# Differential attention and a two-expert feed-forward layer on one core: masks contracted over keys, the heavy bias as three bf16 rows, the routing weights' transposes moved ahead, the end interleaved

## Chip, cores and metric

One Trainium2 chip, one core. The metric is the device time of one execution in microseconds (us); for the kernel before it is the median of three runs.

## What is computed

The input X has 8 rows (batch) of 512 tokens with 128 features, all fp32. Two residual blocks follow each other:

```python
x = x + layernorm(attention(layernorm(x)))
x = x + layernorm(ffn(layernorm(x)))
```

Attention has 16 heads with two score matrices each (differential attention), causal, so 32 "combos" of head and score matrix per row:

```python
A1 = where(causal, Q1 @ K1.T * scaling, -inf);  A2 = where(causal, Q2 @ K2.T * scaling, -inf)
attn = softmax(A1) - lam * softmax(A2)
O = attn @ V;  O = O / rms(O) * rms_scale * 0.2;  out = O @ W_o.T
```

The feed-forward part has a light expert (128 to 64 to 128, gelu) for all tokens and a heavy expert (128 to 512 to 128, gelu) for 128 of the 512 tokens of each row. A coordinate descent of 50 iterations on the token scores, and then a top-128, select them:

```python
out = ffn_light(x);  out[selected] += ffn_heavy(x[selected])     # each with its biases b1, b2
```

## The kernel before

Five instruction streams are written out by hand and joined by semaphores: TensorE (PE), VectorE (DVE), ScalarE (ACT), GpSimd (POOL) and the DMA queue of SyncE (SP). Nothing schedules them; the order in the code is the order on the engine. Numbers such as L770 are lines of this kernel.

**Inputs and small weights.** `small_inputs` lists 20 small loads. `w2l` holds in its first part the light second layer with its bias as row 64, in its second part zeros with the heavy bias `b2_h` as row 64. Identity and a causal table of -1e30 above the diagonal are built on POOL; eight DMAs put their halves into `diag_l` (identity) and `diag_r` (causal table).

**Projections.** For each row, Q, K and V are projected, split into bf16 parts, written to DRAM and read back as stacks.

**Attention.** 64 pairs of heads (8 rows x 8 pairs, loop over the rows with the first and the last row unrolled) run through a software pipeline. For pair n the engines do:

- PE: ten score pieces (`scores`, L800), whose exponentials ACT takes (L905); between them twelve *max tiles* of pair n+3 (`max_tile`, L768 to L772), which serve to find the rows' maxima; the value products of pair n-1 in two parts after pieces 3 and 6 (`values`, L817); the transposes of the split maxima of pair n+2 (`max_transpose`, L786) and of the outputs of pair n-2 (`out_transpose`, L833). `PIECE_TILES` and `MAX_TILES` say which tile follows which piece.
- A max tile has one or two combos. A combo is one matmul of scores and two matmuls that add the causal mask to the last 128 columns: the first with the first 64 query rows of the identity as weights over 128 key columns (L770), the second with the other 64 query rows over the last 64 key columns (L772). Combos with odd number live in partitions 64 to 127, those with even number in 0 to 63.
- DVE reduces each max tile (L935) from a ring of three PSUM banks: `max_tile` on PE waits on `s_maxr` until the tile three before it has been reduced. DVE also normalises the output of pair n-2 (`normalise`, L944 to L951) after the second max tile of a pair, behind `out_transpose`.
- ACT, after the eighth exponential of a pair: the copy of the value product (L895), two more exponentials, the copy of the transposed maxima (`rows_copy`, L888). `out_transpose` on PE waits on `s_mtc` for that copy.
- POOL zeroes the masked half of the diagonal blocks of the exponentials (`mask`, L704), joins and squares outputs (L713, L724), splits maxima (L684 to L690).

In the last row DVE also prepares weights: `feed_forward_weights` (L357 to L365) in pair 62, then three rows' head norms (`normed_heads`, L569), then `normalise` of pair 61. POOL norms two rows (L569) after the masks of pair 62. The last products of values wait on POOL's masks.

**Feed-forward part.** Per row b PE runs the first layers (L1311, five matmuls of 512 columns in fp32), transposes the next row (L1268), then `second_layer(b-1)`: the light second layer (L1276), then for each of four token tiles one fp32 matmul for the heavy bias (L1284, weights `hid` part 0, whose row 64 is ones) and four for the heavy second layer (L1288). The coordinate descent (L1464) and the top-128 (L1479, L1480) run on DVE beside it and give `sel` (L1484). After the seventh `second_layer` (row 6) PE transposes `sel` (L1320), then comes `second_layer` of row 7. DVE copies the transposed weights to `wcol` (L1487).

**The end.** On DVE, for each half of the rows: `routed_sum` of its four rows (L1496), `squares` of its odd rows (L1505), a wait for ACT's squares of the even rows (L1130), the variances (L1517). Only then, half by half: Newton step of the inverse root (L156 to L159) and the final pass (L1525), row by row, each row followed by its output DMA. ACT copies the last two rows' second layers (`ff_copy`, L1162), loads the table for logarithm and exponential (L1223), then squares and takes the roots (L1107, L1115).

## Time and profile before

| | us |
|---|---|
| median of 3 runs (816.03 to 817.37) | 817.17 |
| the profiled execution | 817.36 |
| its span | 815.6 |
| busy: PE | 691.4 (85%) |
| busy: DVE | 666.1 (82%) |
| busy: ACT | 523.9 (64%) |
| busy: POOL | 364.7 (45%) |

The span runs from the first to the last instruction; the execution's time is 1.8 us more. Starts in the profile are counted from the span's start. Matmuls overlap, so what counts of a matmul is the distance from its start to that of the next one, not its own length. PE's granted clock has two levels, 2.4 GHz (1.00) and 1.2 GHz (0.50). The pairs of the attention take from 118 to 651 us, the block after them with the output projection and both norms to about 706 us, the coordinate descent to 753 us, the top-128 to 778 us.

### The profile page before, as it was taken

How to read it: one execution, taken by the hardware profiler on the slowest of the kernel's cores; microseconds unless marked ns; L12 is line 12 of the kernel's file. 1: busy time of each engine (PE TensorE's matmuls, PEld its weight loads, DVE VectorE, ACT ScalarE, POOL GpSimd, SP SyncE). 2: the span in 40 equal slices, each digit the busy share in tenths (PEclk: the TensorE clock that was granted, in tenths of full speed). 3: DMA queues.
4: the chain of work that ended last, by engine and by line, in shares of the span. 5: the costliest groups of instructions: out<-in, count | busy, mean ns of one | idle time of the engine just before them, and what ended most of it. 6: DMA issues, size and time to landing. Idle time of an engine off the chain costs nothing. (4 is left out here: it accounts for less than half of the span.)

```text
span 815.6 us, 23439 instructions
## 1 busy us (share of the span) xinstructions
PE 691.4 (85%) x7520; PEld 413.4 (51%) x7520; DVE 666.1 (82%) x1775; ACT 523.9 (64%) x1031; POOL 364.7 (45%) x949
## 2 busy tenths in 40 slices
PE   0877689999999999999999999999998692599980
PEld 0444345555555555555555555555553291177660
DVE  5666678898888888898988898889895459888947
ACT  0545316777777777787777777777776453678642
POOL 4444414555555555565656565656564730000000
PEclk9998757999999999999999999999997996899995
DMA  4699974222222222212221212122100000000003
GB/s 135 221 376 385 336 266 128 66 60 61 59 62 57 63 62 58 64 57 63 57 69 51 69 52 71 49 62 57 52 4 2 1 2 1 0 1 1 1 1 103
DMA packets 67498, 67.03 MB, mean 82 GB/s; under 512 B 10002, under 2 KB 58068, under 8 KB 67412
## 3 DMA queue, kind: packets, MB, share of 16 engines
q1 hardware_dynamic: 67412, 65.84, 25.5%
q8 instruction: 60, 0.98, 0.5%
q14 instruction: 26, 0.21, 0.1%
HBM read 33.17 MB, written 31.72 MB: 80 GB/s over the span
## 5 line engine op out<-in xcount | busy, mean ns | idle before, releaser
L935 DVE TENSOR_REDUCE nmax<-psum 128x1 f32<-128x512 f32 (+3 forms) x768 | 408.2, 593 | 52.6 <-PE psum L772 52.0
L905 ACT ACTIVATE probs<-psum 128x512 f32<-128x512 f32 x640 | 346.8, 597 | 136.9 <-PE psum L800 136.7
L704 POOL TENSOR_SCALAR_AFFINE_SELECT probs<-probs 128x256 f32<-128x256 f32 (+1 forms) x448 | 191.2, 447 | 192.5 <-ACT probs L905 192.4
L768 PE MATMUL psum<-k_st,q_st 48*128 48x512 bf16 (+3 forms) x1024 | 262.9, 310 | 7.2 <-DVE res L394 2.7
L800 PE MATMUL psum<-q_st,k_st 51*128 51x512 bf16 (+3 forms) x1024 | 214.2, 306 | 5.8 <-ACT probs L905 4.8
L770 PE MATMUL psum<-diag_r,diag_l 64*128 64x128 bf16 x1024 | 206.1, 223 | 0.0
L772 PE MATMUL psum<-diag_r,diag_l 64*128 64x64 bf16 x1024 | 184.4, 192 | 0.0
L817 PE MATMUL psum<-probs,v_aug 128*17 128x512 f32 (+3 forms) x2048 | 167.9, 447 | 2.3 <-POOL probs L704 2.3
L772 PEld LDWEIGHTS psum<-diag_r,diag_l 64*128 64x128 bf16 x1024 | 100.4, 98 | 42.1 <-issue 5.5
L800 PEld LDWEIGHTS psum<-q_st,k_st 51*128 51x128 bf16 x1024 | 68.8, 95 | 70.2 <-ACT probs L905 36.3
L770 PEld LDWEIGHTS psum<-diag_r,diag_l 64*128 64x128 bf16 x1024 | 98.5, 97 | 7.3 <-issue 0.3
L768 PEld LDWEIGHTS psum<-k_st,q_st 48*128 48x128 bf16 x1024 | 87.8, 94 | 21.8 <-DVE nmax L935 4.3
L817 PEld LDWEIGHTS psum<-probs,v_aug 128*17 128x17 f32 x2048 | 48.0, 98 | 83.7 <-issue 74.3
L833 PE MATMUL psum<-ident,o_t 128*128 128x128 f32 x256 | 40.3, 280 | 22.3 <-ACT nrow L888 20.4
L342 POOL TENSOR_TENSOR probs<-res,probs 128x512 bf16<-128x512 f32 x32 | 36.4, 1168 | 38.9 <-ACT probs L458 38.9
L1311 PE MATMUL psum<-xr_t,w1g 128*128 128x512 f32 (+1 forms) x80 | 41.2, 646 | 10.2 <-ACT hid L1174 8.4
L434 PE MATMUL psum<-xn_t,w_qkv 128*128 128x512 f32 x64 | 37.5, 740 | 13.2 <-ACT xn_t L454 13.2
L888 ACT COPY nrow<-psum 12x512 bf16<-12x512 bf16 x64 | 35.7, 558 | 19.9 <-PE psum L786 19.9
L394 DVE TENSOR_TENSOR res<-psum,probs 128x512 f32<-128x512 f32 x32 | 21.5, 688 | 27.4 <-ACT probs L466 27.4
L833 PEld LDWEIGHTS psum<-ident,o_t 128*128 128x128 f32 x256 | 26.8, 140 | 30.8 <-issue 27.4
L1098 POOL TENSOR_TENSOR u<-e,f 8x512 f32<-8x512 f32 x1 | 1.3, 1259 | 91.9 <-ACT f L1216 91.9
L895 ACT COPY o_t<-psum 128x512 f32<-128x512 f32 x64 | 37.1, 580 | 2.7 <-PE psum L817 2.7
(172 smaller groups left out, 822.6 us busy)
## 6 DMA issues: line engine op xcount, KB each, us to landing
q_st<-q_scratch SPq DMA_DIRECT2D x128, 96.0 KB, 2.4
k_st<-k_scratch SPq DMA_DIRECT2D x128, 96.0 KB, 2.5
q_scratch<-probs SPq DMA_DIRECT2D x16, 384.0 KB, 3.4
k_scratch<-probs SPq DMA_DIRECT2D x16, 384.0 KB, 3.1
v_scratch<-v_out SPq DMA_DIRECT2D x8, 544.0 KB, 3.7
v_aug<-v_scratch SPq DMA_DIRECT2D x64, 68.0 KB, 1.8
q_scratch<-probs SPq DMA_DIRECT2D x16, 256.0 KB, 3.1
k_scratch<-probs SPq DMA_DIRECT2D x16, 256.0 KB, 3.0
```

The source lines that it names most:

```text
L434: nc.tensor.matmul(psum[:, 1 + i, :], w_qkv[:, i, :], xn_t[:, s, :], start=True, stop=True).then_inc(s_proj, 1)
L704: ins = nc.gpsimd.affine_select(out=v, in_=v, compare_op=ALU.is_ge, fill=0.0, base=0, pattern=[[0, v.shape[1]], [1, P]], channel_multiplie ...
L768: nc.tensor.matmul(bank[:, a * w:(a + 1) * w], q_st[r0:r0 + KR, s, qb * P:w], k_st[r0:r0 + KR, s, 0:w], start=True, stop=False)
L770: nc.tensor.matmul(bank[:, (a + 1) * w - P:(a + 1) * w], diag_l[r0:r0 + 64, 0, :], diag_r[r0:r0 + 64, 0, :], start=False, stop=False)
L772: ins = nc.tensor.matmul(bank[:, (a + 1) * w - 64:(a + 1) * w], diag_l[r0:r0 + 64, 1, :], diag_r[r0:r0 + 64, 1, 64:P], start=False, stop=True)
L800: ins = nc.tensor.matmul(bank[:, col:col + N - kb * P], k_st[r0:r0 + KM, s, kb * P:(kb + 1) * P], q_st[r0:r0 + KM, s, kb * P:N], start=Tru ...
L817: ins = nc.tensor.matmul(psum[32 * c:32 * c + HV, PV_BANK, kb * P:N], v, probs[:, p % 2, g, bank, col:col + N - kb * P], start=(kb == 0), ...
L833: ins = nc.tensor.transpose(psum[:, OT_BANK, t * P:(t + 1) * P], o_t[:, t * P:(t + 1) * P], ident[:, :])
L895: nc.scalar.copy(o_t[:, :], psum[:, PV_BANK, :]).then_inc(s_pvc, 1)
L905: nc.scalar.activation(probs[:, p % 2, g, j % 2], psum[:, exp_bank(p, j), :], ACT.Exp, scale=SCALE).then_inc(s_prob, 1)
L935: nc.vector.tensor_reduce(nmax[:, p % 2, qb, combos[0]:combos[-1] + 1:2], bank[:, 0:len(combos) * w].rearrange("p (a n) -> p a n", n=w), A ...
L1311: nc.tensor.matmul(psum[0:m, BANK_HID[n % 4], :], w1g[:, w0:w0 + m], xr_t[:, b % 2, :], start=True, stop=True).then_inc(s_hid, 1)
```

## The change

Four edits:

1. The mask in `max_tile` is contracted over keys: `diag_l` now holds two halves of a causal table with the key in the partition, `diag_r` a 64x64 identity. Each of the two mask matmuls covers 64 key columns for all 128 query rows. The DMAs that build both are six instead of eight.
2. The heavy bias no longer is a row of `w2l`. It is loaded to three partitions (`b2h`), centred, split into three bf16 parts, and laid out four times over 512 columns (`b2h_rows`). One bf16 matmul of 512 columns with three rows of ones opens the heavy bank, in place of four fp32 matmuls. `feed_forward_weights` on DVE gets the steps for that.
3. The transposes of `sel` stand after the first layers of row 7, ahead of the seventh `second_layer` (row 6).
4. The end: DVE sums rows in the order 0, 2, 3, 1, 4, 5, 6, 7 and squares rows 1 and 7; ACT squares 0, 2, 3 (ahead of the copy of row 6) and 4, 5 and 6; final passes of the first half stand between sums and squares of the second half.

The diff, cut to its core:

```diff
-        diag_r = sb("diag_r", [P, 2, P], BF16)
+        diag_r = sb("diag_r", [P, 64], BF16)
...
-                    for part in range(2):
-                        for dst, src in ((diag_l, ident_bf), (diag_r, causal_bf)):
-                            sp.dma_start(dst[64 * half:64 * half + 64, part, :], src[64 * part:64 * part + 64, :])\
-                              .then_inc(s_diag, 16)
+                    at = slice(64 * half, 64 * half + 64)
+                    sp.dma_start(diag_r[at, :], ident_bf[0:64, 0:64]).then_inc(s_diag, 16)
+                    for part in range(2):
+                        sp.dma_start(diag_l[at, part, :], causal_bf[64 * part:64 * part + 64, :]).then_inc(s_diag, 16)
...
-            link(nc.vector.memset(w2l[0:LIGHT, 1, :], 0.0))
-            for w, mean in ((w2h, w2h_mean), (w2l, w2l_mean)):
+            for w, mean in ((w2h, w2h_mean), (w2l, w2l_mean), (b2h, b2h_mean)):
...
+            for k in range(3):
+                link(nc.vector.tensor_copy(b2h_parts[:, k, :], b2h[:, 0, :]))
+                if k < 2:
+                    link(nc.vector.tensor_tensor(b2h[:, 0, :], b2h[:, 0, :], b2h_parts[:, k, :], ALU.subtract))
+            of_all = lambda k: b2h_parts[:, k:k + 1, :].to_broadcast([3, QB, D])
+            link(nc.vector.tensor_scalar(b2h_rows[:, :, :], of_all(0), ident[0:3, 0:1], None, ALU.mult))
+            for k in range(1, 3):
+                link(nc.vector.scalar_tensor_tensor(out=b2h_rows[:, :, :], in0=of_all(k), scalar=ident[0:3, k:k + 1],
+                                                    in1=b2h_rows[:, :, :], op0=ALU.mult, op1=ALU.add))
...
-                        nc.tensor.matmul(bank[:, (a + 1) * w - P:(a + 1) * w], diag_l[r0:r0 + 64, 0, :],
-                                         diag_r[r0:r0 + 64, 0, :], start=False, stop=False)
-                        ins = nc.tensor.matmul(bank[:, (a + 1) * w - 64:(a + 1) * w], diag_l[r0:r0 + 64, 1, :],
-                                               diag_r[r0:r0 + 64, 1, 64:P], start=False, stop=True)
+                        for part in range(2):
+                            k0 = (a + 1) * w - P + 64 * part
+                            ins = nc.tensor.matmul(bank[:, k0:k0 + 64], diag_l[r0:r0 + 64, part, :],
+                                                   diag_r[r0:r0 + 64, :], start=False, stop=(part == 1))
...
+        SUM_ORDER = (0, 2, 3, 1, 4, 5, 6, 7)
+        SQUARED_BY_ACT = ((0, 2, 3), (4, 5, 6))
...
+                for b in SQUARED_BY_ACT[0]:
+                    squares(b)
                 ff_copy(B - 2)
+                nc.scalar.preload_act_table_set(LOG_EXP)
+                layer_norm(2, 0)
+                for b in SQUARED_BY_ACT[1][:-1]:
+                    squares(b)
                 ff_copy(B - 1)
-                nc.scalar.preload_act_table_set(LOG_EXP)
-                for h in range(2):
-                    for b in half(h)[::2]:
-                        squares(b)
-                    layer_norm(2, h)
+                squares(SQUARED_BY_ACT[1][-1])
+                layer_norm(2, 1)
...
+                    nc.tensor.matmul(psum[:, BANK_HEAVY, :], ones_bf[:, :], b2h_rows[:, :, :].rearrange("p t d -> p (t d)"),
+                                     start=True, stop=False, skip_group_check=True)
                     for t in range(QB):
-                        nc.tensor.matmul(psum[:, BANK_HEAVY, t * P:(t + 1) * P],
-                                         hid[0:LIGHT + 1, b % 2, 0, t * P:(t + 1) * P],
-                                         w2l[:, 1, :], start=True, stop=False)
...
+                    if b == B - 1:
+                        pe.wait_ge(s_wsel, 1)
+                        for t in range(QB):
+                            ins = nc.tensor.transpose(psum[:, BANK_OP, t * B:(t + 1) * B], sel[:, t * P:(t + 1) * P],
+                                                      ident[0:B, 0:B])
+                        ins.then_inc(s_zt, 1)
                     if b >= 1:
                         second_layer(b - 1)
...
+                for b in SUM_ORDER[:4]:
+                    routed_sum(b)
+                variances(0, 1)
+                for b in SUM_ORDER[4:6]:
+                    routed_sum(b)
+                roots(0)
+                for b in (0, 1):
+                    finished(b)
+                for b in SUM_ORDER[6:]:
+                    routed_sum(b)
+                variances(1, 7)
+                for b in (2, 3):
+                    finished(b)
+                roots(1)
+                for b in half(1):
+                    finished(b)
```

`variances` is the squares of one row, the wait for ACT's squares and the scaling; `roots` the wait for ACT's root and the Newton step; `finished` the final pass of one row.

How this moves instructions, at three places. PE, two max tiles (384 keys with one combo, then 256 keys with two); before:

```order
L768 MATMUL psum<-k_st,q_st 128x384
L770 MATMUL psum<-diag_r,diag_l 128x128
L772 MATMUL psum<-diag_r,diag_l 128x64
L768 MATMUL psum<-k_st,q_st 128x256
L770 MATMUL psum<-diag_r,diag_l 128x128
L772 MATMUL psum<-diag_r,diag_l 128x64
```

and in the changed kernel:

```order
L782 MATMUL psum<-k_st,q_st 128x384
L786 MATMUL psum<-diag_r,diag_l 128x64 x2
L782 MATMUL psum<-k_st,q_st 128x256
L786 MATMUL psum<-diag_r,diag_l 128x64 x2
L782 MATMUL psum<-k_st,q_st 128x256
L786 MATMUL psum<-diag_r,diag_l 128x64 x2
```

The number of matmuls is the same; the first mask matmul of each combo has 64 columns fewer.

PE, from the first layers of row 7 to the last second layer; before (L1311 first layers, L1276 light, L1284 bias, L1288 heavy, L1320 the transposes of `sel`):

```order
L1311 MATMUL psum<-xr_t,w1g 128x512 x4
L1276 MATMUL psum<-w2l,hid 128x128 x4
L1284 MATMUL psum<-w2l,hid 128x128
L1288 MATMUL psum<-w2h,hid 128x128 x4
L1284 MATMUL psum<-w2l,hid 128x128
L1288 MATMUL psum<-w2h,hid 128x128 x4
L1284 MATMUL psum<-w2l,hid 128x128
L1288 MATMUL psum<-w2h,hid 128x128 x4
L1284 MATMUL psum<-w2l,hid 128x128
L1288 MATMUL psum<-w2h,hid 128x128 x4
L1320 MATMUL psum<-ident,sel 128x8 x4
L1276 MATMUL psum<-w2l,hid 128x128 x4
```

and in the changed kernel:

```order
L1333 MATMUL psum<-xr_t,w1g 64x512
L1333 MATMUL psum<-xr_t,w1g 128x512 x4
L1340 MATMUL psum<-ident,sel 128x8 x4
L1299 MATMUL psum<-w2l,hid 128x128 x4
L1306 MATMUL psum<-b2h_rows,ones_bf 128x512
L1310 MATMUL psum<-w2h,hid 128x128 x16
L1299 MATMUL psum<-w2l,hid 128x128 x4
L1306 MATMUL psum<-b2h_rows,ones_bf 128x512
L1310 MATMUL psum<-w2h,hid 128x128 x16
```

The transposes now precede a whole second layer, and one bias matmul stands for four.

DVE, from the first half's variances (L1536) on, in the changed kernel (L1518 sums, L161 to L164 Newton step, L1546 final passes, four to a row):

```order
L1536 TENSOR_SCALAR vg<-ss 128x16
L1518 SCALAR_TENSOR_TENSOR heavy<-heavy,wcol,light 128x128 x8
L161 TENSOR_TENSOR vt<-vr 128x16
L162 TENSOR_TENSOR vt<-vt,vg 128x16
L163 TENSOR_SCALAR vt<-vt 128x16
L164 TENSOR_TENSOR vr<-vr,vt 128x16
L1546 SCALAR_TENSOR_TENSOR heavy<-heavy,vr,x 128x128 x8
L1518 SCALAR_TENSOR_TENSOR heavy<-heavy,wcol,light 128x128 x8
```

and before, from the second half's variances on:

```order
L1517 TENSOR_SCALAR vg<-ss 128x16
L156 TENSOR_TENSOR vt<-vr 128x16
L157 TENSOR_TENSOR vt<-vt,vg 128x16
L158 TENSOR_SCALAR vt<-vt 128x16
L159 TENSOR_TENSOR vr<-vr,vt 128x16
L1525 SCALAR_TENSOR_TENSOR heavy<-heavy,vr,x 128x128 x16
L156 TENSOR_TENSOR vt<-vr 128x16
```

Where before no final pass began ahead of the last variances, eight instructions of final passes now stand ahead of the last two rows' sums.

## Rows read from the trace of the kernel before

**Rows 1.** Busy time by stretch: us, busy of PE, PEld, DVE, ACT, POOL, then PEclk, DMA.
```profile
102.00:118.00 16.00, 14.93 (x107) 8.97 (x103) 14.04 (x29) 1.15 (x2) 2.88 (x14) 0.50 0.86 320
...
145.00:385.00 240.00, 228.68 (x3068) 132.68 (x3066) 214.59 (x475) 180.83 (x357) 140.37 (x417) 1.00 0.21 60
```
**Rows 2.** Timeline of PE: start, us, instruction [idle before <-releaser]; last max tile before `values`.
```profile
409.35 0.22 PE L770 MATMUL psum<-diag_r,diag_l 64*128 64x128 bf16 x1
409.41 0.19 PE L772 MATMUL psum<-diag_r,diag_l 64*128 64x64 bf16 x1
409.43 0.27 PE L768 MATMUL psum<-k_st,q_st 48*128 48x256 bf16 x1
...
409.72 1.27 PE L817 MATMUL psum<-probs,v_aug 128*17 128x384 f32 x16
...
413.98 0.63 PE L833 MATMUL psum<-ident,o_t 128*128 128x128 f32 x4 [0.36 <-ACT nrow L888]
```
**Rows 3.** Timeline of ACT in the same pair.
```profile
411.35 0.60 ACT L905 ACTIVATE probs<-psum 128x512 f32<-128x512 f32 x1 [0.79 <-PE psum L800]
...
413.27 0.56 ACT L888 COPY nrow<-psum 12x512 bf16<-12x512 bf16 x1
```
**Rows 4.** Timeline of DVE: normalise, the fifth max tile of a pair, the next normalise.
```profile
406.58 0.26 DVE L944 RECIPROCAL recip<-psum 128x16 f32<-128x16 f32 x1
...
408.62 0.55 DVE L935 TENSOR_REDUCE nmax<-psum 128x1 f32<-128x384 f32 x1
...
414.64 0.26 DVE L944 RECIPROCAL recip<-psum 128x16 f32<-128x16 f32 x1
```
**Rows 5.** Timeline of PE's weight loads: the one between L772 and L768 of rows 2.
```profile
409.41 0.09 PEld L768 LDWEIGHTS psum<-k_st,q_st 48*128 48x128 bf16 x1
```
**Rows 6.** Timeline of ACT: first exponential of pair 0 and of pair 1.
```profile
118.11 0.60 ACT L905 ACTIVATE probs<-psum 128x512 f32<-128x512 f32 x1 [0.77 <-PE psum L800]
...
128.87 2.01 ACT L905 ACTIVATE probs<-psum 128x512 f32<-128x512 f32 x4
```
**Rows 7.** Timeline of POOL: masks of pair 62 and the last mask.
```profile
632.77 5.13 POOL L704 TENSOR_SCALAR_AFFINE_SELECT probs<-probs 128x256 f32<-128x256 f32 x4 [2.33 <-ACT probs L905]
...
645.60 0.63 POOL L704 TENSOR_SCALAR_AFFINE_SELECT probs<-probs 128x512 f32<-128x512 f32 x1
```
**Rows 8.** Timeline of DVE in the same stretch.
```profile
633.06 3.48 DVE L569 TENSOR_TENSOR attn<-attn,hy 128x1024 f32<-128x1024 f32 x3
```
**Rows 9.** Timeline of PE: second layers of rows 6 and 7.
```profile
781.46 0.39 PE L1284 MATMUL psum<-w2l,hid 65*128 65x128 f32 x2
781.69 1.06 PE L1288 MATMUL psum<-w2h,hid 128*128 128x128 f32 x8
...
786.02 0.41 PE L1320 MATMUL psum<-ident,sel 8*128 8x8 f32 x4
786.36 1.16 PE L1276 MATMUL psum<-w2l,hid 65*128 65x128 f32 x8
```
**Rows 10.** Timeline of DVE: the routing weights and the end.
```profile
777.10 0.68 DVE L1484 SCALAR_TENSOR_TENSOR sel<-key,u 8x512 f32<-8x512 f32 x1
...
786.47 0.19 DVE L1487 COPY wcol<-psum 128x32 f32<-128x32 f32 x1 [8.69 <-PE psum L1320]
...
809.84 2.97 DVE L1525 SCALAR_TENSOR_TENSOR heavy<-heavy,vr,x 128x128 f32<-128x128 f32 x11
```
**Rows 11.** Groups of DVE from 765 us on: busy us, mean ns | idle before <-releaser.
```profile
L1525 DVE SCALAR_TENSOR_TENSOR heavy<-heavy,vr,x 128x128 f32<-128x128 f32 x32 | 8.6, 344 | 0.1
...
L1505 DVE CUSTOM_DVE_ANT_0 light<-heavy 128x128 f32<-128x128 f32 x16 | 3.5, 284 | 0.0
...
L1517 DVE TENSOR_SCALAR vg<-ss 128x16 f32<-128x16 f32 x2 | 0.3, 174 | 3.8 <-ACT light L1130 3.8
```
**Rows 12.** Timeline of ACT: the table load and the first square.
```profile
792.63 1.28 ACT L1223 ACT_TABLE_LOAD   x1
793.92 0.31 ACT L1130 ACTIVATE light<-heavy 128x128 f32<-128x128 f32 x1
```

More of the change, by code:

```diff
@@ L231, in _ @@
                 pool.wait_ge(s_const, 4)
-                for tile, op, fill in ((ident, ALU.not_equal, 1.0), (ident_bf, ALU.not_equal, 1.0),
-                                       (causal_bf, ALU.is_ge, NEG)):
+                for tile, op, fill, sign in ((ident, ALU.not_equal, 1.0, 1), (ident_bf, ALU.not_equal, 1.0, 1),
+                                             (causal_bf, ALU.is_ge, NEG, -1)):
                     nc.gpsimd.affine_select(out=tile[:, :], in_=tile[:, :], compare_op=op, fill=fill, base=0,
-                                            pattern=[[-1, P]], channel_multiplier=1).then_inc(s_const, 1)
+                                            pattern=[[-sign, P]], channel_multiplier=sign).then_inc(s_const, 1)
                 nc.gpsimd.memset(k_st[:, :, :], 1.0).then_inc(s_kones, 1)
@@ L856, in _ @@
                 rows_projected_pe(pe)
[L857 removed]
+                pe.wait_ge(s_diag, 16 * 6)
                 pe.wait_ge(s_res, 4 * B)
@@ L1095, in _ @@
                 nc.gpsimd.memset(one[:, :], 1.0).then_inc(s_hones, 1)
+                nc.gpsimd.memset(ones_bf[:, :], 1.0).then_inc(s_hones, 1)
                 pool.wait_ge(s_ra, 4 + REBASES)
@@ L1314, in _ @@
                         transposed(b + 1)
+                    if b == B - 1:
[4 more added lines that the diff above has]
+                        ins.then_inc(s_zt, 1)
                     if b >= 1:
                         second_layer(b - 1)
-                pe.wait_ge(s_wsel, 1)
-                for t in range(QB):
-                    ins = nc.tensor.transpose(psum[:, BANK_OP, t * B:(t + 1) * B], sel[:, t * P:(t + 1) * P],
-                                              ident[0:B, 0:B])
-                ins.then_inc(s_zt, 1)
                 second_layer(B - 1)
@@ L1508, in squares, with variances, roots @@
                     return ins
-                for h in range(2):
-                    for b in half(h):
-                        routed_sum(b)
-                    for b in half(h)[1::2]:
-                        ins = squares(b)
-                    link(ins)
-                    dve.wait_ge(s_sqr, HALF_ROWS // 2 * (h + 1))
+                def variances(h, by_dve):
+                    link(squares(by_dve))
+                    dve.wait_ge(s_sqr, len(SQUARED_BY_ACT[0]) * (h + 1))
                     nc.vector.tensor_scalar(vg[:, 0, tiles(h)], ss[:, tiles(h)], 1.0 / D, LN_EPS, ALU.mult, ALU.add)\
                       .then_inc(s_ln[2], 1)
-                for h in range(2):
+                def roots(h):
                     dve.wait_ge(s_rsq[2], h + 1)
```

38 lines of the change are left out of this document (22 added, 16 removed).

## The prediction

> **What bounds the kernel now.** I read the busy time by stretch first, then the timelines of single pairs, then the end. In the attention loop PE is busy 228.7 of 240 us and DVE 214.6 [rows 1], which tempts one to call PE the bound. The timelines say otherwise. A pair takes 8.06 us (406.58 to 414.64) [rows 4], and one ring of waits sets it. The ring starts with the score piece that PE issues behind `values` (about 1.2 us after 409.72); its exponential starts on ACT at 411.35 and ACT works through to the copy of the maxima, 413.27 to 413.83; PE's out transposes wait for that copy, 0.36 us, and start at 413.98 [rows 2, 3]. DVE can only then normalise, from 414.64, and reduces tiles back to back. The tile reduced from 408.62 to 409.17 [rows 4] frees the ring bank for the last max tile before `values`: PE starts it at about 409.23, its first mask at 409.35, and `values` start at 409.72 [rows 2]. Then the ring closes. So of the sixteen combos of a pair only the two in that last tile stand on the path. The others fill time in which PE would wait for ACT or for DVE's ring.
>
> At the end of attention the chain passes through POOL: its masks wait, run and release the last products of values [rows 7]. At the end of the kernel DVE waits 8.69 us for the transposes of `sel`, though `sel` has been ready since 777.78, because a whole second layer stands ahead of them [rows 9, 10]; then it waits 3.8 us for ACT's squares [rows 11].
>
> **Masks.** A mask of 128 columns takes 0.06 us from its start to the next (409.35 to 409.41), one of 64 columns 0.02 to 0.03 (409.41 to 409.43) [rows 2]. The saving is about 0.029 us a combo. Two combos on the ring, 61 pairs with a tile ahead: 2 x 0.029 x 61 = 3.5 us. Lower end 0, if weights cannot be swapped in that fast; upper end 5, if the last tile's start moves up as well. Could the swap bind? Between L772 and the matmul after it new weights went in: the load started at 409.41 and its matmul at 409.43 [rows 2, 5], so a load hides behind 64 columns, and I take the full saving. Against this stands a rule of the Trainium skill, page "TensorE: Matmul & The Clock Gate", section "Back-to-back issue gap": a stream of weight loads and matmuls of 128 columns keeps about 81 ns per matmul, so the load would set the pace and fewer columns give nothing. By it this term is 0; the trace does not agree, with 60 ns for such a matmul.
>
> Ahead of the loop 36 max tiles run with the clock at 0.50 [rows 1], so a saved 64 columns is worth about 0.053 us (64 columns at 1.2 GHz), and DVE is busy 14.04 of 16 us there. PE is on the path at the two-combo tiles and in the first, slow pairs: I take 0.6 us, between 0 and 2.5 (all 48 combos). The two DMAs less are worth nothing; the masks are not needed until the projections have ended.
>
> **The bias' preparation.** `feed_forward_weights` loses a memset and gets 11 more steps on 3 partitions: eight short ones of 0.17 to 0.3 (L1517 has 0.174, L944 0.26) [rows 4, 11], three over 512 elements (0.68 as L1484, or less) [rows 10]. With the wait in each that is about 3.7 us more on DVE, in pair 62. What waits is the norm of three rows behind it (633.06, 3.48 us) and then `normalise`. Here the rows show something that decides: POOL's four masks from 632.77 took 5.13 us, which is their own 1.5 or so plus the 3.5 of DVE's three multiplications [rows 7, 8]. The two engines exclude each other while DVE reads two operands from SBUF. From 632.77 to the last mask's end at 646.23 one of the two always held the path: 13.46 us, DVE's 3.5 and what is left for POOL, 10. The new two-operand steps (three subtractions of about 0.15 and two of 0.55) go into the same queue, 1.6 us, and DVE's norms now meet POOL's norms of two rows. I take +1.8 us; between +0.5 (they fall into POOL's pauses) and +3.3 (POOL keeps its turn through its norms and DVE's `normalise` comes last).
>
> **The bias matmul.** A bias takes 0.23 us from its start to the next (781.46 to 781.69) [rows 9]; four per row 0.9. In its place: 512 columns in bf16 at full clock, 0.21, plus two changes of the rows in use; the transposes of `sel`, which use 8 rows, show these: after them the light layer's first matmuls take about 0.2 us longer (1.16 against the 1.06 of eight others, and a pause before) [rows 9]. I take 0.45 us saved a row, between 0.3 and 0.67. The rows 0 to 3 lie beside the coordinate descent: nothing. Rows 4 and 5 stand ahead of the transposes: 0.9 us. Rows 6 and 7 now end beside DVE's work: nothing, once the next part holds.
>
> **The end.** The transposes move ahead of the seventh second layer: 786.02 less 780.57, its start (781.46 less 0.89 for the light part) [rows 9], is 5.45 us, with the 0.9 from above 6.35. DVE starts at 780.1 instead of 786.47. What it has to do then, from the groups [rows 11], with 0.263 us from one pass to the next (2.97 less 0.34, by 10) [rows 10] and 0.22 per square (3.5 by 16): 8 sums 8.4, 8 final passes 8.4, 8 squares 1.7 (16 before), two Newton steps 1.7, the rest 0.5: 20.7 us. ACT has what DVE needs in time: squares of a row take 1.2 us (0.29 an instruction) [rows 12], so rows 0, 2, 3 are squared by 785.0, DVE is there at 785.4; then the copy of row 6, the table load of 1.28 and the roots, until 787.9, where DVE waits some 0.2. The copy of row 6 behind twelve squares delays PE's last second layer by 0.5 us, which then ends at 790.6; DVE wants row 7 at 791.9. So DVE ends at 801.2 instead of 812.81 [rows 10]: 11.5 us less. If the bias saves nothing it is 10.6; if DVE never waits and the bias saves 0.67, 12.3. The last row's output DMA follows as before.
>
> **Sum.** -3.5 - 0.6 + 1.8 - 11.5 = -13.8 us. Against the profiled execution, 817.36, that gives 803.6; it lay 0.2 above the median of the runs, so I forecast 803.4.
>
> **Rivals.**
> *PE is the bound after all.* For it: PE is busy 95% [rows 1]. Then all sixteen combos count, 16 x 0.029 x 61 = 28 us, and the time is 779. Against it: PE waits 0.36 us in each such pair for ACT [rows 2]. Chance 0.04.
> *Small masks cost as much as large ones,* since each needs its own weights and two short ones follow each other. The loop and its run-up give nothing: 807.5. For it: 64-column matmuls never follow each other in this trace. Against it: rows 5. This is what the skill's rule of the gap would do. Chance 0.13.
> *The end stalls on copies.* ACT's squares ahead of the copy of row 6 hold PE and then DVE for longer than I reckoned, or the table load comes into the path with its full 1.3 us, and 4 us of the 11.5 are lost: 807.4. Against it: 0.9 us of slack at row 7. Chance 0.09.
> *Slower: the clock.* If the loop with its shorter masks were granted the lower level of the clock (1.2 GHz), pairs would cost what the first did, 10.76 us (118.11 to 128.87) [rows 6], against 8.06: up to 2.7 us each. From five such pairs on the gain is gone; 20 of them give 803.6 + 54 = 858. For it: before the loop the clock was at 0.50 though PE was busy 93% [rows 1]. Against it: all through the loop it stayed at 1.00. Chance 0.05.
>
> **Numbers.** The forecast has 0.69. The range takes in the two rivals at 807.5 and the bounds: low 800.0 (-3.6 from the unknown ends of the terms), high 809.0 (the slow masks together with +3.3 at the weights). Under 0.2 is left out. A measurement of this kernel can tell about 0.2%, 1.6 us, from no change. Faster 0.95, same 0.01 (a few slow pairs that eat the gain), slower 0.04.
>
> **What would show it.** Right: the 64-column masks start 0.03 us apart; pairs take 8.00 us in place of 8.06, with PE's wait for the copy of the maxima longer than 0.36; the last mask of POOL ends 1.8 us later against the loop's end; `wcol` is copied some 6.4 us earlier and DVE has no idle over 0.3 us from there to its last pass, which takes about 21 us. Wrong: masks 0.05 us apart; pairs at 7.7 us or less (PE was the bound); idle of DVE at row 7's sum or at the roots; a stretch of the loop with PEclk under 1.00.

## The result, and the profile of the changed kernel

| | before | changed |
|---|---|---|
| median of the runs | 816.70 us (816.03 to 817.37) | 804.69 us (803.46 to 807.32) |
| profiled execution | 817.36 us, span 815.6 | 803.46 us, span 801.7 |
| mean granted clock of TensorE | 0.931 | 0.938 |

The ratio is 0.9857, 95% interval 0.983 to 0.9884: 12.0 us less by the medians, 9.5 to 13.9 by the interval. The profiled execution of the changed kernel is the quickest of its four, so its sum comes out larger, 13.8 us of span. I cut both traces at the same instructions and took the starts from the timelines:

| stretch | before | changed | difference | forecast |
|---|---|---|---|---|
| start to the first mask | 94.20 | 93.34 | -0.86 | 0 |
| first mask to the start of the 36th maximum | 22.13 | 21.28 | -0.85 | -0.6 |
| to `normalise` of the first pair | 22.51 | 23.67 | +1.16 | 0 |
| to `normalise` 59 pairs later | 478.63 | 475.22 | -3.41 | -3.5 |
| to the last `normalise` | 31.63 | 31.94 | +0.31 | +1.8 |
| to `sel` | 128.00 | 129.09 | +1.09 | 0 |
| `sel` to `wcol` | 9.37 | 3.25 | -6.12 | -6.4 |
| `wcol` to DVE's end | 26.34 | 21.21 | -5.13 | -5.1 |
| to the last record | 2.75 | 2.75 | 0 | 0 |

The loop and the end moved as forecast. The three differences of about 1 us where none was forecast say nothing: in four kernels whose code is the old one there (before, end alone, transposes alone, interleaving alone) these stretches take 93.05 to 94.20, 22.51 to 23.68 and 128.00 to 129.55 us. What the line of the last `normalise` hides is told below.

**The loop.** Timeline of PE in the changed kernel, the last max tile before `values`, which answers to [rows 2]:

```profile
406.77 0.28 PE L782 MATMUL psum<-k_st,q_st 48*128 48x256 bf16 x1
406.89 0.22 PE L786 MATMUL psum<-diag_r,diag_l 64*128 64x64 bf16 x2
406.95 0.27 PE L782 MATMUL psum<-k_st,q_st 48*128 48x256 bf16 x1
407.06 0.22 PE L786 MATMUL psum<-diag_r,diag_l 64*128 64x64 bf16 x2
...
411.47 0.63 PE L847 MATMUL psum<-ident,o_t 128*128 128x128 f32 x4 [0.39 <-ACT nrow L902]
```

Two mask matmuls now stand in 0.06 us (406.89 to 406.95), where one of 128 columns took that before. The wait for the copy of the maxima went from 0.36 to 0.39 us. DVE's `normalise` of two neighbouring pairs, with the run of maxima between them:

```profile
404.13 0.26 DVE L958 RECIPROCAL recip<-psum 128x16 f32<-128x16 f32 x1
...
409.56 2.54 DVE L949 TENSOR_REDUCE nmax<-psum 128x2 f32<-128x256 f32 x5
412.13 0.26 DVE L958 RECIPROCAL recip<-psum 128x16 f32<-128x16 f32 x1
```

The pair takes 8.00 us (404.13 to 412.13) against 8.06 [rows 4]. By the rule of the Trainium skill that the prediction weighed (page "TensorE: Matmul & The Clock Gate", section "Back-to-back issue gap") the shorter mask would have given nothing; the trace does not agree, masks of 64 columns with their own weights start about 0.03 us apart.

**The end of attention.** DVE in pair 62 of the changed kernel, from the second bf16 part of the bias on:

```profile
627.30 0.54 DVE L373 CAST b2h_parts<-b2h 3x128 bf16<-3x128 f32 x1
...
628.31 1.84 DVE L373 CAST b2h_parts<-b2h 3x128 bf16<-3x128 f32 x1
630.18 1.92 DVE L377 TENSOR_SCALAR b2h_rows<-b2h_parts,ident 3x512 bf16<-3x512 bf16 x1
632.14 1.58 DVE L379 SCALAR_TENSOR_TENSOR b2h_rows<-b2h_parts,ident,b2h_rows 3x512 bf16<-3x512 bf16 x2
633.76 0.29 DVE L973 TENSOR_REDUCE hv<-sq 128x8 f32<-128x128 f32 x1
633.96 3.90 DVE L583 TENSOR_TENSOR attn<-attn,hy 128x1024 f32<-128x1024 f32 x3
637.78 0.24 DVE L958 RECIPROCAL recip<-psum 128x16 f32<-128x16 f32 x1
```

and POOL:

```profile
628.09 3.87 POOL L583 TENSOR_TENSOR attn<-attn,hy 128x1024 f32<-128x1024 f32 x2
631.92 6.20 POOL L718 TENSOR_SCALAR_AFFINE_SELECT probs<-probs 128x256 f32<-128x256 f32 x6
638.77 0.46 POOL L727 TENSOR_TENSOR attn<-o_half 128x128 f32<-128x128 f32 x1 [0.65 <-DVE o_half L965]
639.19 0.63 POOL L718 TENSOR_SCALAR_AFFINE_SELECT probs<-probs 128x512 f32<-128x512 f32 x1
```

A cast of 3 x 128 elements took 1.84 us and a scaling of 3 x 512 took 1.92, the length of one norm of POOL (3.87 by 2): both waited for POOL's turn to end. Then POOL's six masks, 0.41 us each when alone, took 6.20 us among DVE's norms. The steps on the bias took 8.0 us of DVE (625.68 to 633.72), where the prediction had 3.7. It had counted only DVE's steps with two operands in SBUF as excluded by POOL. These rows show two steps with one operand that waited as well. The Trainium skill states this (page "SBUF — State Buffer", section "Who interferes with whom"): copy, cast and `tensor_scalar` can, when their operands meet the conditions of its two-port modes, take the port pair that DVE shares with GpSimd, for the whole instruction. The trace agrees, with 1.84 and 1.92 us.

What PE does at this place, in the changed kernel, then in the kernel before:

```profile
638.79 1.09 PE L847 MATMUL psum<-ident,o_t 128*128 128x128 f32 x4 [7.33 <-issue]
639.81 4.23 PE L831 MATMUL psum<-probs,v_aug 128*17 128x512 f32 x32
```

```profile
645.37 2.35 PE L817 MATMUL psum<-probs,v_aug 128*17 128x512 f32 x32 [0.58 <-POOL probs L704]
```

PE's transposes start behind DVE's `normalise` of 637.78, which stands behind the preparation and the norms, and PE idles 7.33 us for them. The last 32 products then run with PEclk 0.54 and take 4.23 us instead of 2.35. The prediction had no term for this.

And yet this stretch came out at +0.31, not at +1.8 or more. Busy time by stretch (us, busy of PE, PEld, DVE, ACT, POOL, then PEclk) of before, 617 to 649, and of the changed kernel, 622 to 632 and 632 to 645:

```profile
617.00:649.00 32.00, 25.21 (x198) 8.56 (x196) 15.63 (x38) 18.61 (x37) 20.73 (x38) 0.79 0.01 2
```

```profile
622.00:632.00 10.00, 8.49 (x96) 3.06 (x88) 9.45 (x20) 8.72 (x18) 7.87 (x12) 1.00 0.01 3
632.00:645.00 13.00, 5.49 (x38) 2.14 (x39) 7.57 (x14) 1.84 (x4) 8.39 (x11) 0.61 0.00 0
```

In the profiled execution of before, the pairs from 617 us on ran partly at 1.2 GHz; in that of the changed kernel PE had the full clock there (1.00 up to 632), and the low level came later, with the wait for DVE (0.61 from 632 to 645). The first difference is not the change's doing, since unchanged code shows it too: from pair 59 to the last `normalise` the five profiled kernels without the preparation take 28.58 to 31.63 us. Those with it in pair 62 and POOL's norms where they were take 31.94 (changed), 32.16 (masks in all but one tile) and 33.37 (bias alone). So this stretch cost about 2.5 us more on average, an estimate from eight traces, and the +0.31 is the pairing with the slowest execution of the old code.

**The end.** PE, and DVE from the routing weights on:

```profile
772.71 4.70 PE L1333 MATMUL psum<-xr_t,w1g 128*64 128x512 f32 x10
777.34 0.41 PE L1340 MATMUL psum<-ident,sel 8*128 8x8 f32 x4
777.68 1.16 PE L1299 MATMUL psum<-w2l,hid 65*128 65x128 f32 x8
778.77 0.38 PE L1306 MATMUL psum<-b2h_rows,ones_bf 3*128 3x512 bf16 x1
779.09 3.84 PE L1310 MATMUL psum<-w2h,hid 128*128 128x128 f32 x32
783.42 1.13 PE L1299 MATMUL psum<-w2l,hid 65*128 65x128 f32 x8 [0.49 <-ACT light L1182]
```

```profile
777.79 0.19 DVE L1509 COPY wcol<-psum 128x32 f32<-128x32 f32 x1 [2.57 <-PE psum L1340]
...
794.70 4.29 DVE L1546 SCALAR_TENSOR_TENSOR heavy<-heavy,vr,x 128x128 f32<-128x128 f32 x16
```

DVE waits 2.57 us for the transposes where it waited 8.69 [rows 10]. No instruction of DVE after 777.79 has a wait in its row; its last pass ends at 798.99, so it works 21.2 us in one piece. The bias matmul holds PE for 0.32 us (778.77 to 779.09) where four took 0.9 [rows 9], and the copy of row 6 comes 0.49 us late for PE, as forecast (0.5).

### The profile page after: what moved, and what is told of

It is laid out like the page before. It is cut to its first block and busy times, and to the rows that moved or that the text cites. A ratio compares the mean times of both kernels' runs of the same rounds, so it can differ in the third digit from the quotient of the medians.

```text
span 801.7 us, 23337 instructions
## 1 busy us (share of the span) xinstructions
PE 678.6 (85%) x7464; PEld 395.0 (49%) x7464; DVE 670.8 (84%) x1769; ACT 526.1 (66%) x1047; POOL 366.4 (46%) x950
## 3 DMA queue, kind: packets, MB, share of 16 engines
q1 hardware_dynamic: 67256, 65.79, 26.5%
## 5 line engine op out<-in xcount | busy, mean ns | idle before, releaser
L782 PE MATMUL psum<-k_st,q_st 48*128 48x512 bf16 (+3 forms) x1024 | 256.2, 310 | 7.1 <-DVE res L408 2.5
L814 PE MATMUL psum<-q_st,k_st 51*128 51x512 bf16 (+3 forms) x1024 | 206.9, 302 | 8.9 <-ACT probs L919 5.9
L786 PE MATMUL psum<-diag_r,diag_l 64*128 64x64 bf16 x2048 | 200.8, 193 | 0.0
L786 PEld LDWEIGHTS psum<-diag_r,diag_l 64*128 64x128 bf16 x2048 | 167.1, 98 | 52.7 <-issue 6.1
L831 PE MATMUL psum<-probs,v_aug 128*17 128x512 f32 (+3 forms) x2048 | 165.3, 442 | 0.0
L448 PE MATMUL psum<-xn_t,w_qkv 128*128 128x512 f32 x64 | 36.7, 726 | 13.8 <-ACT xn_t L468 13.8
L408 DVE TENSOR_TENSOR res<-psum,probs 128x512 f32<-128x512 f32 x32 | 21.4, 688 | 27.1 <-ACT probs L480 27.1
L480 ACT CAST probs<-psum 128x512 bf16<-128x512 f32 x32 | 18.1, 585 | 28.0 <-DMA k_scratch<-probs 23.3
L1486 DVE SCALAR_TENSOR_TENSOR key<-f,tt 8x512 f32<-8x512 f32 x49 | 33.3, 679 | 3.6 <-ACT f L1223 2.1
```

Of the source, the lines that this page charges most:

```text
L448: nc.tensor.matmul(psum[:, 1 + i, :], w_qkv[:, i, :], xn_t[:, s, :], start=True, stop=True).then_inc(s_proj, 1)
L782: nc.tensor.matmul(bank[:, a * w:(a + 1) * w], q_st[r0:r0 + KR, s, qb * P:w], k_st[r0:r0 + KR, s, 0:w], start=True, stop=False)
L786: ins = nc.tensor.matmul(bank[:, k0:k0 + 64], diag_l[r0:r0 + 64, part, :], diag_r[r0:r0 + 64, :], start=False, stop=(part == 1))
L814: ins = nc.tensor.matmul(bank[:, col:col + N - kb * P], k_st[r0:r0 + KM, s, kb * P:(kb + 1) * P], q_st[r0:r0 + KM, s, kb * P:N], start=Tru ...
L831: ins = nc.tensor.matmul(psum[32 * c:32 * c + HV, PV_BANK, kb * P:N], v, probs[:, p % 2, g, bank, col:col + N - kb * P], start=(kb == 0), ...
L1486: last = nc.vector.scalar_tensor_tensor(out=key[:, 0, :], in0=f[:, :], scalar=K_ROUTE ** k, in1=tt[:, k:k + 1].to_broadcast([B, N]), op0=A ...
```

## Experiments

Each kernel was timed beside the kernel before on the same chip. Differences are the ratio applied to 816.5 us, with their intervals.

| kernel | median | before | ratio, 95% | difference |
|---|---|---|---|---|
| masks alone | 810.22 | 815.97 | 0.9927 (0.9911, 0.9942) | -6.0 (-7.3, -4.7) |
| heavy bias alone | 819.06 | 815.97 | 1.0034 (1.002, 1.0047) | +2.8 (+1.6, +3.8) |
| end alone | 805.82 | 815.97 | 0.9875 (0.9854, 0.9896) | -10.2 (-11.9, -8.5) |
| preparation moved | 803.11 | 815.97 | 0.9833 (0.9808, 0.9858) | -13.6 |
| POOL's norms late | 802.75 | 816.51 | 0.9825 (0.9803, 0.9846) | -14.3 |
| both moved | 799.68 | 816.51 | 0.9805 (0.9786, 0.9825) | -15.9 |
| masks in one tile only | 812.37 | 816.51 | 0.9959 (0.9935, 0.9983) | -3.3 |
| masks in all but that tile | 798.29 | 816.51 | 0.9784 (0.9763, 0.9805) | -17.6 |
| both moved, that tile small | 799.46 | 815.93 | 0.9801 (0.9776, 0.9825) | -16.2 |
| both moved, that tile single | 811.29 | 815.93 | 0.9945 (0.9924, 0.9966) | -4.5 |
| transposes ahead alone | 817.01 | 815.93 | 1.0006 (0.9992, 1.0019) | +0.5 (-0.7, +1.6) |
| interleaving alone | 814.33 | 816.50 | 0.9978 (0.9966, 0.9991) | -1.8 (-2.8, -0.7) |

### The masks alone

```diff
-                        nc.tensor.matmul(bank[:, (a + 1) * w - P:(a + 1) * w], diag_l[r0:r0 + 64, 0, :],
+                        for part in range(2):
...
```

> The kernel before with the new masks alone (contracted over keys, two matmuls of 64 columns). Theory, only the two combos of the tile ahead of the second part of `values` are on the ring: pairs at 8.00 us against 8.06, 59 pairs give 3.4 us, the run-up 0.5; 812.8 us, less up to 3 more if the last pairs are granted the full clock as they were in the changed kernel (810). Rival, PE is the bound: 16 combos x 0.029 us x 61 pairs = 28 us, about 789. Rival, small masks cost as much as large ones: no gain, 816.7.

Pairs at 8.01 us, 475.52 us for the 59 pairs (before 478.63), and 21.13 us from the first mask to the 36th maximum (22.13). That is 4.1 us of the 6.0, which the interval (from 4.7) does not quite reach down to; the rest is not placed. PE is not the bound, and small masks do not cost as much as large ones.

### The heavy bias alone

```diff
+            for k in range(3):
+                link(nc.vector.tensor_copy(b2h_parts[:, k, :], b2h[:, 0, :]))
...
+                    nc.tensor.matmul(psum[:, BANK_HEAVY, :], ones_bf[:, :], b2h_rows[:, :, :].rearrange("p t d -> p (t d)"),
```

> The kernel before with the new heavy bias alone (rows prepared on DVE in pair 62, one matmul of 512 columns a row). Theory, as forecast: the preparation costs 1.8 us at the end of attention; the bias matmuls give 0.45 us in each of the rows 4, 5, 6 and, as the old end has DVE waiting for the last second layer's copy only in part, 0 to 0.45 in row 7: -1.35 to -1.8; the sum is about 0, 816.7 within 0.8. Rival, the preparation costs what its instructions took in the changed kernel, 7.6 us on DVE, with about half of it on the path (3.8): about 818.9. Rival, it is hidden: 815.1.

Slower, which the forecast of this part (about 0) missed; it came where the first rival had it (818.9). From `sel` to DVE's end it took 34.18 us against 35.71: 1.5 gained, as expected. So the preparation costs 2.8 + 1.5 = 4.3 us, an estimate (3.1 to 5.3 by the interval of the ratio alone). Its own trace shows the same waits as above:

```profile
644.54 1.09 PE L847 MATMUL psum<-ident,o_t 128*128 128x128 f32 x4 [7.33 <-issue]
645.56 4.13 PE L831 MATMUL psum<-probs,v_aug 128*17 128x512 f32 x32
```

Up to the last `normalise` it is 1.7 to 4.8 us longer than the five traces without the preparation. The stage behind it took 129.08 us, which is what it takes without the preparation too (128.00 to 129.65).

### The end alone

```diff
+                    if b == B - 1:
+                        pe.wait_ge(s_wsel, 1)
...
+                variances(0, 1)
+                for b in SUM_ORDER[4:6]:
+                    routed_sum(b)
+                roots(0)
```

> The kernel before with the end alone: transposes of `sel` ahead of the seventh second layer, squares and passes interleaved, the old bias and the old masks. Theory: `wcol` is copied 5.45 us earlier, and DVE then works without idle for about 21.2 us: -10.6 us, 806.1. Rival, the longer heavy part of row 6 (0.45 us more than in the changed kernel) keeps DVE waiting at the sums of rows 6 and 7: -9.5, 807.2. Rival, only the transposes' time is gained and the interleaving gives nothing: -5.5, 811.2.

Close to the theory (-10.6). `sel` to DVE's end: 4.02 + 21.38 = 25.40 us against 35.71; in the changed kernel 24.46, so the bias matmuls give 0.94 there, forecast 0.9. The three parts sum to -13.4 us, the whole change has -11.7 (-13.9 to -9.5): nothing is lost between them that could be told.

### The preparation moved

```diff
+                heavy_bias_rows(link)
                 head_newton(dve, link, 1)
```

`heavy_bias_rows` holds the steps on `b2h` that stood in `feed_forward_weights`; PE waits for its last one ahead of the first layers.

> The changed kernel with all steps on b2h (mean, subtraction, three bf16 parts, the rows) taken out of pair 62 and put behind `head_means(1)`, where DVE waited 5.6 us for ACT. Theory, the preparation was on the path at the end of attention: DVE's norms of three rows start 7 us earlier, meet POOL's, and POOL's last mask ends 3 to 5 us earlier: about 800.5 (799.0 to 802.0) against 804.7. Rival, POOL's own masks and norms set the end and the preparation lay beside them: within 0.8 of 804.7. Rival, the new place is not free (POOL's norms exclude DVE's two-operand steps there, and the fourth row of heads comes late): 1 us above the theory's value.

By the ratios 1.9 us better than the changed kernel, which the two intervals do not tell apart, and less than the theory's 3 to 5. DVE is free indeed (its norms start at 629.38, 14.0 us behind `normalise` of pair 59, against 20.5 in the changed kernel), but POOL's last mask does not follow:

```profile
632.25 1.62 POOL L728 TENSOR_SCALAR_AFFINE_SELECT probs<-probs 128x512 f32<-128x512 f32 x1
633.84 0.40 POOL L748 TENSOR_TENSOR sq<-attn 128x128 f32<-128x128 f32 x1
634.20 3.82 POOL L593 TENSOR_TENSOR attn<-attn,hy 128x1024 f32<-128x1024 f32 x2
637.97 2.19 POOL L728 TENSOR_SCALAR_AFFINE_SELECT probs<-probs 128x256 f32<-128x256 f32 x6
```

POOL's own norms, 3.82 us, stand ahead of six masks whose data are there, and the last mask ends 25.7 us behind `normalise` of pair 59 (26.3 in the changed kernel). A second queue was as long as the first, which is the first rival's mechanism.

### POOL's norms late, alone and with the preparation moved

```diff
-                        if is_last(b) and p == PAIRS - 2:
+                        if is_last(b) and p == PAIRS - 1:
```

> The changed kernel with POOL's norms of two rows (3.9 us) put behind its last mask, where it waited 4.5 us for the last normalise, instead of ahead of the last pair's masks; the preparation of the bias stays in pair 62. Theory, POOL's own queue sets the end of attention: the last mask comes 2.5 to 3.9 us earlier counted from `normalise` of pair 59 (23.2 in place of 26.3), and the kernel takes about 801.5 against some 804 for the changed one on this chip. Rival, DVE's long queue (preparation, then three norms, then normalise) sets it: POOL only waits elsewhere, no gain.

> Both moves: POOL's norms behind its last mask and the bias' preparation behind `head_means(1)`. Theory: with POOL's norms out of the way the 3.4 us by which the preparation delays DVE do not lie beside anything any more, so both gains come out: last mask 22.5 us after normalise of pair 59 (25.8 with the preparation alone moved), about 800.5, of the order of 1 us under the kernel with the norms alone moved. Rival: the exponentials of the last pair set it as soon as POOL is free, and it equals the kernel with the norms alone moved.

POOL's norms late alone gives 2.6 us by the ratios, again not told apart from the changed kernel. The last mask ends 24.9 us behind pair 59, not 23.2 as forecast: now DVE's long queue sets the end (preparation from 628.50, norms 633.64 to 637.68, and POOL's last four masks take 4.44 us among them), which was the rival. Its casts took 0.31 us and the scaling 0.34, with no norm of POOL beside them: this shows that the 1.84 and 1.92 of above were waits. With both moved, POOL and PE read:

```profile
633.60 0.77 POOL L728 TENSOR_SCALAR_AFFINE_SELECT probs<-probs 128x256 f32<-128x256 f32 x2 [0.64 <-ACT probs L929]
634.33 0.46 POOL L737 TENSOR_TENSOR attn<-o_half 128x128 f32<-128x128 f32 x1
635.07 0.63 POOL L728 TENSOR_SCALAR_AFFINE_SELECT probs<-probs 128x512 f32<-128x512 f32 x1 [0.28 <-ACT probs L929]
635.67 0.40 POOL L748 TENSOR_TENSOR sq<-attn 128x128 f32<-128x128 f32 x1
636.03 3.82 POOL L593 TENSOR_TENSOR attn<-attn,hy 128x1024 f32<-128x1024 f32 x2
```

```profile
634.55 2.48 PE L841 MATMUL psum<-probs,v_aug 128*17 128x512 f32 x32
637.73 0.66 PE L857 MATMUL psum<-ident,o_t 128*128 128x128 f32 x4 [0.70 <-ACT o_t L919]
```

The masks now wait for ACT's exponentials, the last ends 21.4 us behind pair 59, and PE's last 32 products take 2.48 us at the full clock where the changed kernel's took 4.23. PEclk from 614 to 638 is 1.00. This execution was the quickest of its five (797.33 us), so the 21.4 us is a best case: two later kernels with the same end took 26.5 and 22.9. Their last products took 2.48 us too. The same products can be compared in all fourteen traces. In the eight kernels without the preparation or with both moves they take 2.35 to 2.49 us, at the full clock. In the five with the preparation in pair 62 they take 3.29 to 4.44 us, with PEclk 0.52 to 0.70, and with the preparation alone moved 4.04 us, behind a wait of 2.98 us for POOL. So part of the price of either queue is the clock after PE's wait, about 1.8 us by 4.23 less 2.48 (an estimate).

This kernel takes 799.68 us, ratio 0.9805 (0.9786 to 0.9825), which lies just under the changed kernel's interval (from 0.983): it beats both the kernel before and the changed one. The two moves are worth 4.2 us together, and each alone ran into the other queue.

### Masks in one tile only, and in all but that tile

```diff
-                        for part in range(2):
+                        for part in range(2) if k == 7 else ():
```

(`k != 7` in the second kernel, and the score matmul closes the group where no mask follows.)

> The changed kernel with the mask matmuls left out of eleven of the twelve max tiles of a pair (14 of 16 combos); only the tile ahead of the second part of `values` keeps them. This leaves out a part of the computation: the maxima are then over all keys of those tiles. Theory, only that tile's masks are on the ring: pairs stay at 8.00 us, the run-up gets about 1 us shorter: 803. Rival, PE is the bound and every combo counts: 14 x 0.058 x 61 = 50 us, 755. Rival, DVE's maxima or ACT's exponentials bind alone: 8.00 as well, but then the kernel of the next run gains nothing.

> The changed kernel with the mask matmuls left out of the one max tile ahead of the second part of `values` (2 of 16 combos), the others kept; it leaves out that part of the computation. Theory, these two are on the ring: pairs at 7.88 us (2 x 0.058 less), 61 x 0.116 = 7.1 us, about 797.5. Rival, the gain of the change came from elsewhere (every tile a little): 1/8 of what all would give, and pairs stay near 8.00.

Leaving out the two combos of one tile gave 5.9 us in all by the ratios, and in the loop 468.36 us for the 59 pairs against 475.22, 0.116 us a pair, exactly 2 x 0.058, and pairs of 7.89 us:

```profile
409.32 0.26 DVE L958 RECIPROCAL recip<-psum 128x16 f32<-128x16 f32 x1
...
417.21 0.26 DVE L958 RECIPROCAL recip<-psum 128x16 f32<-128x16 f32 x1
```

Leaving out the other fourteen gave nothing where the clock was full: 8.01 us a pair (325.06 to 333.07). So the ring of the prediction stands. But that kernel is 8 us slower than the changed one, and this no theory of mine had. Busy time by stretch:

```profile
425.00:429.00 4.00, 3.42 (x38) 1.45 (x31) 3.36 (x9) 3.08 (x7) 2.42 (x6) 1.00 0.36 106
429.00:433.00 4.00, 4.00 (x27) 1.10 (x29) 3.06 (x7) 1.84 (x4) 2.38 (x9) 0.57 0.08 17
433.00:446.00 13.00, 11.69 (x131) 5.34 (x127) 11.02 (x25) 10.24 (x21) 7.03 (x20) 1.00 0.24 69
446.00:450.00 4.00, 3.96 (x26) 1.21 (x25) 3.58 (x8) 1.99 (x4) 2.53 (x9) 0.57 0.05 10
```

TensorE, relieved of matmuls that filled its waits, was at 1.2 GHz for most of each of the two stretches with 0.57. It happened seven times in the 59 pairs, and a pair with such a stretch took 8.7 to 9.0 us (`normalise` at 429.77, the next at 438.74). This is the prediction's slower rival in small: a loop that does less was granted less. With the masks of the change the loop stayed at 1.00, and the two kernels differ ahead of the fall only in those matmuls. It is no accident of one execution: the mean granted clock over its ten is 0.911 to 0.930, over the changed kernel's four 0.933 to 0.938.

### The order of the tiles

```diff
-..., EVEN[2], ODD[4], EVEN[3], ODD[5], EVEN[4], EVEN[5])
+..., EVEN[2], ODD[5], EVEN[3], ODD[4], EVEN[4], EVEN[5])
```

(The second kernel has `EVEN[2], EVEN[3], ODD[4], ODD[5]` there. Both stand on the one with both moves.)

> The kernel with POOL's norms late and the preparation moved (799.7 us), and the order of the max tiles changed: the tile ahead of the second part of `values` is the one with 128 keys and two combos, and the one with 256 keys and two combos takes its later place. All matmuls and all maxima are the same, only their order differs. Theory, that tile alone is on the ring: it has 256 score columns fewer (0.107 us at 2.4 GHz), so pairs take 7.89 us and 61 pairs give 6.5 us: 793.2. Rival, the ring closes elsewhere too (the 512-column tile now comes two places later, and DVE's maxima of it delay the next pair): 0 to 3 us. Rival, PE, less busy in no way, still is granted the lower clock in some stretches: 795 to 800 with PEclk under 1.00.

> The same base, but the tile ahead of the second part of `values` is the one with 384 keys and one combo (its neighbour in the order). Theory: it has 128 score columns and one combo's masks fewer, 0.053 + 0.058 = 0.111 us, pairs at 7.89 us, 61 pairs give 6.8 us: 792.9. Rival, two tiles of the same row group now follow each other and lose what overlap of the two groups gave: 794 to 797.

Both theories missed. The small tile came where its first rival had it (0 to 3 us): 0.3 us by the ratios, not told from nothing. It shortened PE's part of the ring (`values` start 0.33 us behind the tile instead of 0.44), and the pair takes 8.05 us all the same. DVE shows why:

```profile
409.50 0.56 DVE L959 TENSOR_REDUCE nmax<-psum 128x1 f32<-128x384 f32 x1 [0.81 <-PE psum L796]
409.98 0.27 DVE L983 TENSOR_REDUCE hv<-sq 128x128 f32 x1
410.17 2.81 DVE L959 TENSOR_REDUCE nmax<-psum 128x2 f32<-128x512 f32 x5
412.90 0.25 DVE L968 RECIPROCAL recip<-psum 128x16 f32<-128x16 f32 x1
```

The five maxima ahead of `normalise` take 2.81 us, 2.54 in the changed kernel, since the 512-column tile moved into them, and `normalise` starts when they end. DVE had next to no room there: in the changed kernel too its maxima end (412.10) just as PE's transposes do. Shortening PE's part by moving DVE's larger maximum to a tighter place gained nothing. The tile of one combo made it worse, 8.2 us a pair, and far worse than its rival's 794 to 797. There too `normalise` starts as the maxima end, and PE's transposes no longer wait for the copy. DVE waits 0.96 us for the first tile behind `values` (0.66 in the changed kernel) and needs 0.69 us for it (0.56), as it now has two combos. So the ring there closes through DVE; why PE brings that tile so late stays open.

### The end in its two halves

```diff
+                    if b == B - 1:
+                        pe.wait_ge(s_wsel, 1)
...
-                pe.wait_ge(s_wsel, 1)
```

(The first kernel. The second has the new order on ACT and DVE instead, with the transposes where they were.)

> The kernel before with the transposes of `sel` ahead of the seventh second layer and nothing else. Theory: DVE starts 5.4 us earlier, the order of its work stays, and it waits for row 7's copy and for ACT's squares, which start only when ACT's copies and the table load are through: of 5.4 us about 4 to 5 arrive, 811.5 to 812.5 against 816.5; the interleaving then accounts for the other 5 to 6 of the end's 10.2. Rival, ACT's squares bind fully: ACT is the same as before, and only 1 to 2 us arrive (815).

> The kernel before with the interleaved order of squares, roots and passes on ACT and DVE, but with the transposes of `sel` behind the seventh second layer as before. Theory, now that the transposes alone gave nothing: DVE starts as late as before (9.4 us behind `sel`) and then works without idle for 21.3 us, so 30.6 in place of 35.7 us from `sel` to DVE's end: -5.1, 811.3; the transposes are worth their 5 to 6 us only on top of it. Rival, ACT's squares now stand ahead of the copy of row 6, and PE's last second layer waits for that copy: row 7 comes to DVE late and 1 to 3 us are lost, 812.5 to 814. Rival, interleaving alone gives nothing either, each part needs the other: 816.5.

From the start of `sel` to the end of DVE's last pass, in the profiled executions:

| | old order on ACT and DVE | new order |
|---|---|---|
| transposes behind | 35.71 us | 32.90 us |
| transposes ahead | 35.83 us | 25.40 us |

The transposes alone give nothing in the trace or by the ratio, not even the 1 to 2 us of the rival; DVE starts 5.4 us earlier and gives it back in one wait, for ACT's squares, which stand behind ACT's copies of rows 6 and 7:

```profile
793.98 0.17 DVE L1517 TENSOR_SCALAR vg<-ss 128x16 f32<-128x16 f32 x1 [9.25 <-ACT light L1130]
```

The new order alone gives 2.8 us in the trace and 1.8 by the ratio, not 5.1; its first rival named the reason. ACT's squares, fed late, now hold the copy of row 6, PE its last second layer, and DVE the sum of row 7:

```profile
791.59 2.05 PE L1284 MATMUL psum<-w2l,hid 65*128 65x128 f32 x8 [5.66 <-ACT light L1167]
```

```profile
800.03 1.14 DVE L1504 SCALAR_TENSOR_TENSOR heavy<-heavy,wcol,light 128x128 f32<-128x128 f32 x4 [2.23 <-ACT heavy L1167]
```

PE idled 5.66 us there and then ran with PEclk 0.50 (791.5 to 796.0): from the first light matmul to the copy of its result the last second layer took 7.8 us (791.59 to 799.41), where the one before it took 5.45 (780.06 to 785.51). Those 2.4 us are about what DVE waits for row 7, and what the gain lacks of the 5.1. So it is not the order alone but the low clock behind PE's wait that made the loss.

Neither half is worth much alone; together they are worth 10.3 us.

## Why the prediction was right, and where it was not

- **The ring and the masks in the loop.** Right in mechanism and size: 3.41 us over 59 pairs, forecast 3.5 over 61; only the tile named is on the ring, shown by the two kernels that leave masks out. The two matmuls' spacing was 0.03 us as read from [rows 2, 5].
- **The run-up.** 0.82 to 1.0 us in every kernel with the new masks in full and the old order of tiles, forecast 0.6. What follows it is a wait of varying length (1.78 to 3.6 us between the 36th maximum and the first exponential), which took it back in the profiled execution.
- **The preparation.** The term that was mis-sized, and whose working missed two steps. Forecast +1.8 (0.5 to 3.3). The bias alone puts it at 4.3 (3.1 to 5.3), the traces of the stretch at about 2.5, and taking it out of pair 62 gave 1.9 back, 4.2 with POOL's norms moved; so it is above the forecast, by how much stays open. First, casts and scalings of 3 partitions waited for POOL as well, up to a whole norm each: the steps took 8.0 us of DVE, forecast 3.7, and 4.9 with POOL's norms out of the way. Second, PE idled 7.33 us behind them, and its last products ran at the low clock, 4.23 us for 2.35. The check that I had named, the last mask of POOL 1.8 us later against the loop's end, came out the other way (26.3 us behind pair 59 against 28.8), because the clock in the last pairs differed between the two executions: a row of one execution could not have shown this term.
- **The bias matmul.** 0.94 us at the end, forecast 0.9. A whole second layer takes 5.08 us (767.63 to 772.71) where it took 5.45 (770.58 to 776.03), so 0.37 a row, forecast 0.45: the bias falls from 0.9 to 0.32, and the matmuls around it give part of that back.
- **The end.** 11.25 us (6.12 + 5.13), forecast 11.5; DVE works 21.2 us without a wait, forecast 20.7 to 21. But its two halves are no sum of independent gains, as the text's "5.45 with the 0.9 is 6.35" may read: it came out since DVE's whole chain was timed in the new order, with ACT's work laid beside it.
- **The sum.** -13.8 was forecast and -12.0 measured by the medians, with an interval (9.5 to 13.9) that just holds the forecast. The direction of the miss is that of the preparation; that it is the whole of it is not shown. Alone, the masks gave 1.9 us more than their two terms (6.0 for 4.1), which nothing explains, and the bias cost 2.8 more than expected, so errors offset each other in part, which is luck. That the profiled execution has -13.8 of span is luck too, by a clock that favoured it.
- **The rivals.** None came true for the change itself. The clock's, the slower one, did happen in the kernel with fourteen combos' masks left out.

## What to carry to other kernels

Find the one wait that closes the ring of a loop and count only the instructions between its links; test it by taking out the work on the link, and the work beside it, in two kernels. Before shortening one chain, measure the room of the next: here the maxima of DVE had none, POOL's queue was as long as DVE's, and ACT's squares held what the early transposes freed. Small DVE steps put beside long POOL instructions can each cost the length of one of those, so put them where POOL is idle. When a change makes TensorE wait for several us, look at the granted clock of what follows: here the wait's second price was about 1.8 us.

## What the runs showed of the hardware

- A DVE cast of 3 x 128 elements took 1.84 us and a scaling of 3 x 512 took 1.92 with a multiplication of POOL (1.93 us) beside it, and 0.31 and 0.34 without.
- TensorE's clock fell to 1.2 GHz seven times in the loop that had fourteen combos' mask matmuls fewer (PEclk 0.93 from 400 to 500), and never in the changed kernel's loop (1.00 from 145 to 600): here, leaving out work that the time did not depend on lowered the clock.
- Behind an idle of 7.33 us of PE its last 32 products of the attention took 4.13 to 4.44 us in three kernels (PEclk 0.52 to 0.56); in eight others, with PEclk 1.00, they took 2.35 to 2.49 us.
- The same code from pair 59 to the last `normalise` took 31.63, 28.90, 28.58 and 29.44 us in four executions (before, end alone, transposes alone, interleaving alone), with PEclk 0.79 in the first and 0.88 in the third. Terms of 1 or 2 us there need many runs.
